# A softmax attention stage in which the row maxima run six steps ahead of the scores that use them, instead of eight

## The chip, the cores and the metric

The kernel runs on one core of one Trainium2 chip. The metric is the device time of one execution in microseconds (us), lower is better. Engines are named as in the profile: PE is TensorE's matmuls, PEld its weight loads, DVE is VectorE, ACT is ScalarE, POOL is GpSimd, SP is SyncE, which here only issues transfers (SPq is its queue).

## What is computed

Six sublayers over 8 batches of 512 tokens with 128 features: a mixture of 8 experts, softmax attention with rotary position codes, the same mixture again, a mixture of 16 experts with a capacity, linear attention, and the 16-expert mixture again. The change lies in the softmax attention alone:

```python
q = _apply_rope((x @ Wq.T + bq).reshape(B, L, H, hd), cos, sin)    # B=8, L=512, H=16, hd=8
k = _apply_rope((x @ Wk.T + bk).reshape(B, L, H, hd), cos, sin)
v = (x @ Wv.T + bv).reshape(B, L, H, hd)
scores = jnp.einsum('bqhd,bkhd->bhqk', q, k) / np.sqrt(hd)
attn = jax.nn.softmax(scores, axis=-1)
out = jnp.einsum('bhqk,bkhd->bqhd', attn, v).reshape(B, L, D)
return out @ Wo.T + bo
```

## The kernel before

Every engine has its own program, written out by hand; engines meet only through semaphores, and each engine takes its instructions in order. In the attention stage all programs run over the same list of steps `(G, j)`. A group `G` is four heads of one batch, so a batch `b` has four groups (`g = G % 4`, called below the first to the fourth group of a batch) and there are 32 groups. A step `j` of a group is one head; the loops run from `G = 4 - EARLY` to `G = GROUPS + LATE`, four steps for each group, and a table of conditions in the function `step` of every engine says what it does in a step.

**The work of one step on PE** (`step`, L1375), in this order: two of the four score matmuls of head `j` of group `G` (`scores`, L1303; each gives 128 keys by 512 queries); four matmuls that weigh the values with the exponentials of the group before (`weigh`, L1328); the third score matmul; in some steps one piece of other work of the batches around it; the fourth score matmul; and two pairs of matmuls that compute plain scores with the queries on the partitions, only so that their maximum over the keys can be taken (`maxima`, L1313 and L1315). The other pieces are the projections of a later batch (`turn_front` L1285, `project_front` L1291, `values_front` L1296), the turn and the projection of attention outputs (`turn_values` L1341, `turn_out` L1347, `project` L1353) and the routing of an earlier batch for the next mixture (`turn_rows` L1362, `route_logits` L1368).

**The way of a maximum.** DVE reduces each pair of such matmuls to 128x2 row maxima (`maxima`, L1936). After the fourth head of a group it makes the negated maxima in three short instructions (`negmax`, L1945 to L1947). PE turns them with one small matmul into PSUM bank 7 (`negmax`, L1335), ACT copies the result to SBUF (`negmax`, L985), and SP writes it by two small transfers into two extra rows of the queries' operand (`max_rows`, L602). The score matmuls of that group (L1303) wait for these rows (`max_rows_in`): the maximum is subtracted inside the matmul, and ACT then only takes exponentials (`exp`, L972). The maxima of a group are computed two groups, that is eight steps, before its scores (`AHEAD = 2`): in step `(G, j)` those of head `j` of group `G + 2`. DVE makes the negated maxima of `G + 2` at the end of step `(G, 3)`; PE turns them at the end of step `(G + 1, 0)`; ACT copies them in step `(G + 1, 1)`.

**Bank 7** is shared by all the pieces that go between (`negmax` too). PE keeps in `read` the semaphore that says that the bank was last read, and waits for it before the next piece that writes there.

**SP's order.** For each group SP issues the loads of the group three ahead (`load`, L593 to L596), then the maxima rows of the next group, and in the first group of a batch then the rows of the mixture's outputs that a batch two ahead needs (`fetch`, L432), a clearing transfer (L474) and the storing of the rotated queries and keys (`store`, L563 and L567):

```python
                        load(G + 3)
                    if 0 <= G + 1 < GROUPS:
                        max_rows(G + 1)
                    if g == 0 and 2 <= b + 2 < NG:
                        fetch(L - 1, b + 2)
```

`max_rows(G + 1)` begins with a wait for ACT's copy. DVE uses the fetched rows in `combine_front` (L1880, which calls `gather`, L1596), whose first half stands at the end of step 1 of a batch's first group, and its second half before the maxima of step 1 of the second group, together with statistics (L1586). In step 1 of the third group `residual` (L1965, L1968, L1586) stands before DVE's maxima, in the fourth group one `rope` (L1919) in each step. `normalised` (L1954, L1957) stands between the two maxima of every step 1, and PE's `turn_values` at the end of step 1.

Of the kernel before, what the change touches and what calls it, by code (L numbers as in the profile page):

```python
# [56 lines left out]
GROUPS = NG * 4  # L57
QK_RING = 4
HI_RING = 3
AHEAD = 2  # L60
V_RING = 3
EARLY = 8
LATE = 16
# [66 lines left out]
def build(nc, x_in, cst_in, w_in, ex0_in, ex1_in, out):  # L130
# [5 lines left out]
    with ctx:  # L136
# [301 lines left out]
        def batch(n):  # L438
            return 0 <= n < NG
# [399 lines left out]
        def _(act):  # L839
# [86 lines left out]
            def attention(L):  # L926
                def front_rows(b):
                    act.wait_ge(s_tr, rows0(L) + b + 1)
                    act.activation(XT[:, 0, :], bank(7), ACT.Copy).then_inc(s_xt, 1)

                def first_parts():
                    act.wait_ge(s_v0, 1)
                    act.activation(LN[:, 8, 0:GT], LN[:, 6, 0:GT], ACT.Sqrt).then_inc(s_d0, 1)
                    front_rows(0)
                    for w in range(2):
                        act.wait_ge(s_rot0, w + 1)
                        act.activation(QP[:, 0, w, :], QF[:, w, :], ACT.Copy).then_inc(s_hi0, 1)
                        act.wait_ge(s_r10, w + 1)
                        act.activation(QP[:, 1, w, :], QR[:, w, :], ACT.Copy).then_inc(s_mid0, 1)

                def high_part(b):
                    act.wait_ge(s_rot, b)
                    act.wait_ge(s_qd, STORES * b)
                    act.activation(QP[:, 0], QF[:, :, :], ACT.Copy).then_inc(s_hi, 1)

                def middle_part(b):
                    act.wait_ge(s_r1, b)
                    act.activation(QP[:, 1], QR[:, :, :], ACT.Copy).then_inc(s_mid, 1)

                def batch_rows(r, n=7):  # L950
                    act.wait_ge(s_tr2, r + 1)
                    act.activation(XT[:, 1, :], bank(n), ACT.Copy).then_inc(s_xt2, 1)

                def ranks(r, n=7):
                    act.wait_ge(s_rank, NG * ffn_of(L + 1) + r + 1)
                    act.activation(RKB[:, r % 2, :], bank(n, 0, GT * E0), ACT.Copy).then_inc(s_rk, 1)

                def last_deviation():
                    cols = slice((NG - 1) * GT, NG * GT)
                    act.wait_ge(s_v7, 1)  # L960
                    act.activation(LN[:, 8, cols], LN[:, 6, cols], ACT.Sqrt).then_inc(s_d7, 1)

                def last_rows():
                    rows = XRB[:, (NG - 1) % 2]
                    act.wait_ge(s_xs2, NG)
                    act.activation(rows[:, 1, :, 0:D], rows[:, 0, :, 0:D], ACT.Copy).then_inc(s_row, 1)

                def exp(G, j, k):
                    act.wait_ge(s_e, 16 * G + 4 * j + k + 1)
                    if k == 0 and j == 0 and G >= 2:  # L970
                        act.wait_ge(s_av, G - 1)
                    act.activation(PT[:, G % 2, j, k, :], bank(4 + k % 2),  # L972
                                   ACT.Exp, scale=float(1.0 / np.sqrt(HD))).then_inc(s_exp, 1)

                def values(G):
                    act.wait_ge(s_av, G + 1)
                    if G > 0:
                        act.wait_ge(s_tp, G)
                    act.activation(OT[:, :], bank(6), ACT.Copy).then_inc(s_ot, 1)  # L979

                def negmax(G):
                    act.wait_ge(s_nmp, G + 1)
                    if G > 0:
                        act.wait_ge(s_nmi[(G - 1) % QK_RING], 32 * ((G - 1) // QK_RING + 1))
                    act.activation(NMT[0:32, :], bank(7, 0, P)[0:32, :], ACT.Copy).then_inc(s_nmt, 1)  # L985

                def out_rows(b):
                    act.wait_ge(s_ap, b + 1)
                    act.activation(AT[:, :], bank(7), ACT.Copy).then_inc(s_at, 1)

                def step(G, j):
                    b, g = G // 4, G % 4
                    has_e = 0 <= G < GROUPS
                    if has_e:
                        exp(G, j, 0)
                    if j == 0 and g == 2 and batch(b - 1):
                        out_rows(b - 1)
                    if j == 1 and 0 <= G + 1 < GROUPS:
                        negmax(G + 1)
                    if has_e:  # L1000
                        exp(G, j, 1)
                    if j == 0 and g == 0 and batch(b - 3) and b - 3 != NG - 2:
                        ranks(b - 3)
                    if j == 1 and G == GROUPS:
                        batch_rows(NG - 2, 0)
                    if j == 0 and G == GROUPS + 1:
                        ranks(NG - 2, 2)
                    if j == 2 and G == GROUPS + 2:
                        last_deviation()
                    if j == 3 and g == 2 and batch(b + 2):  # L1010
                        front_rows(b + 2)
                    if has_e:
                        exp(G, j, 2)
                        exp(G, j, 3)
                    if j == 3 and 0 <= G - 1 < GROUPS:
                        values(G - 1)
                    if j == 2 and g == 1 and batch(b - 2) and b - 2 != NG - 2:
                        batch_rows(b - 2)
                        if b - 2 == NG - 1:
                            last_rows()  # L1020
                    if j == 0 and g == 0 and batch(b + 1) and b + 1 > 0:
                        high_part(b + 1)
                    if j == 1 and g == 0 and batch(b + 1) and b + 1 > 0:
                        middle_part(b + 1)

                first_parts()
                for G in range(4 - EARLY, GROUPS + LATE):
                    for j in range(4):
                        step(G, j)
# [111 lines left out]
        def _(pe):  # L1141
# [139 lines left out]
            def attention(L):  # L1281
# [24 lines left out]
                def maxima(G, j, w):  # L1306
                    n = 2 * j + w
                    head, a, r, z = n // GT, n % GT, G % QK_RING, G % HI_RING
                    if 8 * G + n < 2:
                        pe.wait_ge(s_rope, 4)  # L1310
                    if 8 * G + n >= 2:
                        pe.wait_ge(s_mr, 8 * G + n - 1)
                    pe.matmul(bank(2 * w), QS[0:HALF, r, head, P * a:P * a + P], KS[0:HALF, r, head, :],  # L1313
                              start=True, stop=True)
                    pe.matmul(bank(2 * w + 1), QH[HALF:P, z, head, P * a:P * a + P], KH[HALF:P, z, head, :],  # L1315
                              start=True, stop=True).then_inc(s_m, 1)
# [57 lines left out]

                def step(G, j, read):  # L1375
                    b, g = G // 4, G % 4
                    has_e, has_m, has_w = 0 <= G < GROUPS, 0 <= G + AHEAD < GROUPS, 0 <= G - 1 < GROUPS
                    if has_e:
                        if j == 0:
                            pe.wait_ge(s_nmi[G % QK_RING], 32 * (G // QK_RING + 1))  # L1380
# [10 lines left out]
                        route_ranks(NG - 2, 2)  # L1391
                    if has_e:
                        scores(G, j, 2)

                    if j == 1 and g == 0 and batch(b + 1):
                        pe.wait_ge(*read)
                        values_front(b + 1)
                        read = (s_va, b + 2)  # L1400
                    if j == 2 and g == 1 and batch(b - 2) and b - 2 != NG - 2:
                        pe.wait_ge(*read)
                        turn_rows(b - 2)
                        read = (s_xt2, b - 1)
# [16 lines left out]
                    if has_e:  # L1421
                        scores(G, j, 3)
                    if has_m:
                        H = G + AHEAD
                        if j == 0:
                            pe.wait_ge(s_st[H % QK_RING], LOADS * (H // QK_RING + 1))
                            pe.wait_ge(s_hi_in[H % HI_RING], LOADS * (H // HI_RING + 1))
                        maxima(H, j, 0)
                        maxima(H, j, 1)
                    if j == 0 and 0 <= G + 1 < GROUPS:  # L1430
                        pe.wait_ge(*read)
                        negmax(G + 1)
                        read = (s_nmt, G + 2)
                    if j == 1 and 0 <= G - 2 < GROUPS:
                        pe.wait_ge(*read)
                        turn_values(G - 2)
# [144 lines left out]
        def _(dve):  # L1581
# [295 lines left out]
            def attention(L):  # L1877
# [120 lines left out]

                def step(G, j):
                    b, g = G // 4, G % 4  # L2000
                    has_m = 0 <= G + AHEAD < GROUPS
                    if j == 1 and g == 0 and batch(b + 1):
                        values_front(b + 1)
                    if j == 1 and g == 1 and batch(b + 2):
# [12 lines left out]
                    if g == 3 and batch(b + 2):  # L2017
                        rope(b + 2, j)
                    if has_m:
                        maxima(G + AHEAD, j, 0)  # L2020
                    if j == 1 and 0 <= G - 2 < GROUPS:
                        normalised(G - 2)
                    if has_m:
                        maxima(G + AHEAD, j, 1)
                    if j == 3 and has_m:
                        negmax(G + AHEAD)
                    if j == 1 and g == 0 and batch(b + 2):
                        combine_front(b + 2, 0)
                    if j == 3 and g == 1 and batch(b - 2) and b - 2 != NG - 2:
# [166 lines left out]
```

## Time and profile before

| | |
|---|---|
| median of 3 runs | 1547.53 us (1543.95 to 1551.39) |
| the profiled execution, its own time | 1546.1 us |
| its span, first to last instruction | 1544.3 us |
| busy in the span: PE, DVE, ACT, POOL | 1183.1, 827.8, 733.6, 728.8 us |
| first and last maxima (DVE L1936) | start at 303.1 and 740.6 us |
| first and last scores (PE L1303) | start at 322.9 and 764.4 us |

The attention stage fills the span from about 300 to 765 us. A row of the timeline gives the start, the time the work took, the engine, the line, the operation and what it writes and reads; in square brackets the idle time of the engine just before it and what ended it.

### The profile page before, as it was taken

The page shows a single profiled execution, that of the slowest core. Times are in us where ns is not written, and L with a number is a line of the kernel's source. Part 1 is how long each engine was busy: PE and PEld are TensorE (multiplying, and loading weights), DVE is VectorE, ACT ScalarE, POOL GpSimd, SP SyncE. Part 2 cuts the span into 40 slices and gives each one's busy share as a digit, 9 for nine tenths or more (in the row PEclk, how much of TensorE's full clock was granted, in tenths as well). Part 3 has the DMA queues.
Part 4 walks back from the last instruction along what each step waited for, and adds up shares of the span by engine and source line. Part 5 has one row for each costly group of instructions (what it writes and reads, how often), then busy time and mean ns, then how long its engine had stood idle before and what let it go on. Part 6 is the DMA issues. An engine that isn't in the chain of part 4 may idle for free.

```text
span 1544.3 us, 23273 instructions
## 1 busy us (share of the span) xinstructions
PE 1183.1 (77%) x7328; PEld 786.7 (51%) x7328; DVE 827.8 (54%) x2695; ACT 733.6 (48%) x1492; POOL 728.8 (47%) x968
## 2 busy tenths in 40 slices
PE   3229997389899999999818999519999656459994
PEld 3229996122223232322317988417898545448884
DVE  7602221598999998989431266542126476512224
ACT  3214443147777777677614455314444555324441
POOL 3785444021323535544363457763554166535543
PEclk9999999579999999999958999759999877679998
DMA  9237774443553553442026777433567130125586
GB/s 283 82 109 222 223 213 154 135 130 98 163 155 98 162 150 90 124 142 59 5 82 194 235 234 231 141 113 124 176 209 232 34 117 31 35 86 177 176 249 200
DMA packets 164073, 226.83 MB, mean 147 GB/s; under 512 B 20656, under 2 KB 123440, under 8 KB 163952
## 3 DMA queue, kind: packets, MB, share of 16 engines
q1 hardware_dynamic: 125488, 177.19, 39.1%
q0 software_dynamic: 18304, 37.65, 7.0%
q10 hardware_dynamic: 20160, 10.50, 2.3%
q8 instruction: 60, 0.98, 0.3%
q14 instruction: 61, 0.50, 0.1%
HBM read 152.81 MB, written 72.20 MB: 146 GB/s over the span
## 4 chain that ended last, share of the span: by engine, by line
PE 49%; DVE 21%; DMA 11%; POOL 8%; issue 6%; SPq 3%; ACT 2%; POOLq 0%; DVEq 0%; ACTq 0%
PE PS L1228 15%; PE PS L1238 15%; DVE arena L1936 7%; DMA arena<-dispatched 6%; POOL dispatched L643 5%; PE PS L1328 3%; PE PS L1303 3%; PE PS L1218 2%; DVE BST L1586 2%; PE PS L1291 2%; DMA YC<-expert_out 2%; PE PS L1313 1%; DMA qk_products<-arena 1%; DVE X L1596 1%; ACT arena L972 1%
## 5 line engine op out<-in xcount | busy, mean ns | idle before, releaser
L898 ACT ACTIVATE arena<-PS,arena 128x256 f32<-128x256 f32 (+1 forms) x568 | 268.5, 497 | 403.4 <-PE PS L1228 397.6
L668 POOL DMA_INDIRECT expert_out<-arena x316 | 303.1, 959 | 327.0 <-issue 242.0
L972 ACT ACTIVATE arena<-PS 128x512 f32<-128x512 f32 x512 | 286.0, 595 | 128.6 <-PE PS L1303 127.3
L1238 PEld LDWEIGHTS PS<-arena 128*128 128x128 f32 x2528 | 303.5, 192 | 16.7 <-issue 3.7
L1936 DVE TENSOR_REDUCE arena<-PS 128x2 f32<-128x1024 f32 x256 | 301.9, 1217 | 15.0 <-PE PS L1315 14.6
L1238 PE MATMUL PS<-arena 128*128 128x128 f32 x2528 | 305.8, 275 | 3.1 <-DVE arena L1802 3.1
L1228 PE MATMUL PS<-arena 128*128 128x256 f32 (+1 forms) x1136 | 304.3, 412 | 0.0
L1802 DVE TENSOR_TENSOR arena<-PS,arena 128x256 f32<-128x256 f32 (+1 forms) x142 | 64.4, 453 | 390.2 <-PE PS L1238 390.2
L1228 PEld LDWEIGHTS PS<-arena 128*128 128x128 f32 x1136 | 209.2, 194 | 45.3 <-issue 3.6
L643 POOL DMA_INDIRECT dispatched<-arena x192 | 185.9, 968 | 81.8 <-issue 59.9
L1303 PE MATMUL PS<-arena 96*128 96x512 bf16 x512 | 169.6, 386 | 9.1 <-DMA arena<-arena 3.8
L1218 PE MATMUL PS<-CST,arena 128*128 128x128 f32 x316 | 62.1, 288 | 120.7 <-DMA arena<-dispatched 113.8
L1328 PE MATMUL PS<-arena 128*9 128x512 f32 x1024 | 133.5, 594 | 2.1 <-ACT arena L979 1.7
L1303 PEld LDWEIGHTS PS<-arena 96*128 96x128 bf16 x512 | 45.2, 98 | 158.2 <-ACT arena L972 132.1
L1792 DVE COPY arena<-PS 128x256 f32<-128x256 f32 (+1 forms) x142 | 63.6, 448 | 103.3 <-PE PS L1218 102.7
L1313 PE MATMUL PS<-arena 64*128 64x512 bf16 x256 | 84.8, 395 | 32.7 <-DMA arena<-qk_products 18.2
L1218 PEld LDWEIGHTS PS<-CST,arena 128*128 128x128 f32 x316 | 39.0, 147 | 129.5 <-issue 68.3
L1596 DVE SCALAR_TENSOR_TENSOR X<-YC,GATE,X 128x128 f32<-128x128 f32 x256 | 73.7, 349 | 24.3 <-DMA YC<-expert_out 23.5
L1315 PE MATMUL PS<-arena 64*128 64x512 bf16 x256 | 84.8, 395 | 0.0
L824 POOL DMA_INDIRECT dispatched<-arena x64 | 63.1, 986 | 21.4 <-issue 17.1
L1313 PEld LDWEIGHTS PS<-arena 64*128 64x128 bf16 x256 | 18.4, 94 | 99.3 <-DVE arena L1936 48.3
L760 POOL TENSOR_TENSOR LN<-BST 128x4 f32<-128x4 f32 x14 | 2.9, 206 | 139.0 <-DVE BST L1586 138.9
(247 smaller groups left out, 1243.6 us busy)
## 6 DMA issues: line engine op xcount, KB each, us to landing
arena<-experts SPq DMA_DIRECT2D x142, 578.0 KB
qk_products<-arena SPq DMA_DIRECT2D x48, 384.0 KB, 4.0
arena<-qk_products SPq DMA_DIRECT2D x64, 288.0 KB
arena<-dispatched SPq DMA_DIRECT2D x110, 129.0 KB, 2.8
dispatched<-FILL SPq DMA_DIRECT2D x32, 322.5 KB, 6.6
YC<-expert_out SPq DMA_DIRECT2D x36, 256.0 KB, 3.3
arena<-qk_products SPq DMA_DIRECT2D x64, 128.0 KB, 5.0
YC<-expert_out ACTq DMA_DIRECT2D x28, 256.0 KB, 4.8
```

The source lines that it names most:

```text
L643: pool.indirect_dma_start(buffer_of(L), bass.IndirectOffsetOnAxis(ap=SLOT[:, k, t:t + 1], axis=0), XR[:, k, t, :], None).then_inc(s_disp, 16)
L668: pool.indirect_dma_start(YK, bass.IndirectOffsetOnAxis(ap=ID[:, s:s + 1], axis=0), YS[:, s, :], None).then_inc(s_yo[r], 16)
L898: act.activation(HT[:, tau % PAIR, q, 0:S * P], hidden_chunk(S, q), func, bias=WE[:, r, 2 * DFF + q:2 * DFF + q + 1]).then_inc(s_g, 1)
L972: act.activation(PT[:, G % 2, j, k, :], bank(4 + k % 2), ACT.Exp, scale=float(1.0 / np.sqrt(HD))).then_inc(s_exp, 1)
L1218: mm = pe.transpose(bank(4, P * s, P * s + P), XP[:, r, s, 0:D], ident)
L1228: pe.matmul(hidden_chunk(size(f, tau), q), WE[:, r, q * P:q * P + P], XPT[:, tau % PAIR, 0:N], start=True, stop=True).then_inc(s_h, 1)
L1238: mm = pe.matmul(bank(6, P * s, P * s + P), HT[:, tau % PAIR, q, P * s:P * s + P], WE[:, r, DFF + q * D:DFF + q * D + D], start=(q == 0), ...
L1303: pe.matmul(bank(4 + k % 2), KS[0:STACK, G % QK_RING, j, P * k:P * k + P], QS[0:STACK, G % QK_RING, j, :], start=True, stop=True).then_inc ...
L1313: pe.matmul(bank(2 * w), QS[0:HALF, r, head, P * a:P * a + P], KS[0:HALF, r, head, :], start=True, stop=True)
L1328: mm = pe.matmul(bank(6)[32 * j:32 * j + HD + 1, :], VA[:, G // 4 % V_RING * GT + k, G % 4 * 4 + j, :], PT[:, G % 2, j, k, :], start=(k == ...
L1596: ins = dve.scalar_tensor_tensor(out=X[:, t, :], in0=YC[:, b % 2, k, j, :], scalar=GATE[:, k, t:t + 1], in1=X[:, t, :], op0=ALU.mult, op1= ...
L1936: dve.tensor_reduce(MX[:, G % 2, head:4:2, a], PS[:, 1024 * w:1024 * w + 1024].rearrange("p (a b) -> p a b", a=2), AX_X, ALU.max).then_inc ...
```

## The change

The maxima run six steps ahead: in step `(G, j)` PE and DVE take the head that stands six steps later in the list, so steps 0 and 1 take heads 2 and 3 of group `G + 1`, and steps 2 and 3 take heads 0 and 1 of group `G + 2`. The negated maxima of `G + 1` are now made by DVE at the end of step `(G, 1)`, turned by PE in step `(G, 2)` after the third score matmul, and copied by ACT in step 2 after its second exponential. SP's program and POOL's are the same text as before.

```diff
-AHEAD = 2
+LEAD = 6
 # ACT, step(G, j)
-                    if j == 1 and 0 <= G + 1 < GROUPS:
-                        negmax(G + 1)
                     if has_e:
                         exp(G, j, 1)
+                    if j == 2 and 0 <= G + 1 < GROUPS:
+                        negmax(G + 1)
 # PE, step(G, j, read)
+                    H, h = divmod(4 * G + j + LEAD, 4)
+                    has_m = 0 <= H < GROUPS
...
                     if has_e:
                         scores(G, j, 2)
+                    if j == 2 and 0 <= G + 1 < GROUPS:
+                        pe.wait_ge(*read)
+                        negmax(G + 1)
+                        read = (s_nmt, G + 2)
...
                     if has_m:
-                        H = G + AHEAD
-                        if j == 0:
+                        if h == 0:
                             pe.wait_ge(s_st[H % QK_RING], LOADS * (H // QK_RING + 1))
                             pe.wait_ge(s_hi_in[H % HI_RING], LOADS * (H // HI_RING + 1))
-                        maxima(H, j, 0)
-                        maxima(H, j, 1)
-                    if j == 0 and 0 <= G + 1 < GROUPS:
-                        pe.wait_ge(*read)
-                        negmax(G + 1)
-                        read = (s_nmt, G + 2)
+                        maxima(H, h, 0)
+                        maxima(H, h, 1)
 # DVE, step(G, j)
                     if has_m:
-                        maxima(G + AHEAD, j, 0)
+                        maxima(H, h, 0)
                     if j == 1 and 0 <= G - 2 < GROUPS:
                         normalised(G - 2)
                     if has_m:
-                        maxima(G + AHEAD, j, 1)
-                    if j == 3 and has_m:
-                        negmax(G + AHEAD)
+                        maxima(H, h, 1)
+                    if h == 3 and has_m:
+                        negmax(H)
                     if j == 1 and g == 0 and batch(b + 2):
                         combine_front(b + 2, 0)
```

Where the instructions stand, in the order in which the built program issues them. The rows of the changed kernel carry its own line numbers, on PE the same as before and on DVE two lower. In square brackets are the semaphores that a row waits for: `negmax_ready` is DVE's negated maxima, `negmax_copied` ACT's copy, `max_done` DVE's reduction, `y_gathered` the fetched rows.

PE before, in the fourth group of a batch, from the end of step 0 to the fourth score matmul of step 1:

```order
L1313 MATMUL PS<-arena 128x512 [waits max_done]
L1315 MATMUL PS<-arena 128x512
L1335 MATMUL PS<-CST,arena 32x128 [waits negmax_ready,rope_read]
L1303 MATMUL PS<-arena 128x512 [waits exp_done] x2
L1328 MATMUL PS<-arena 9x512 x4
L1303 MATMUL PS<-arena 128x512 [waits exp_done]
L1291 MATMUL PS<-XT,WT 128x512 [waits negmax_copied]
L1303 MATMUL PS<-arena 128x512 [waits exp_done]
```

PE of the changed kernel, in the same group from the end of step 1 to the fourth score matmul of step 2:

```order
L1341 MATMUL PS<-CST,arena 128x128 [waits av_copied,rope_read]
L1341 MATMUL PS<-CST,arena 128x128 x3
L1303 MATMUL PS<-arena 128x512 [waits exp_done] x2
L1328 MATMUL PS<-arena 9x512 x4
L1303 MATMUL PS<-arena 128x512 [waits exp_done]
L1335 MATMUL PS<-CST,arena 32x128 [waits negmax_ready,av_normalised]
L1291 MATMUL PS<-XT,WT 128x512 [waits negmax_copied]
L1303 MATMUL PS<-arena 128x512 [waits exp_done]
```

The turning L1335 stood at the end of step 0, a whole step behind DVE's work on it and with four score and weighing rows before the next user of bank 7. It now stands in the middle of step 2, directly in front of that user (L1291, which waits for ACT's copy) and of the fourth score matmul.

DVE before, in the first group of a batch, step 1:

```order
L1927 TENSOR_TENSOR arena<-PS,WT 128x64x8 [waits av_done,projected]
L1936 TENSOR_REDUCE arena<-PS 128x2 [waits max_scores_done]
L1954 RECIPROCAL arena<-PS 128x16 [waits av_transposed]
L1957 TENSOR_TENSOR arena<-PS,arena 128x4x32 [waits dve_step]
L1936 TENSOR_REDUCE arena<-PS 128x2 [waits max_scores_done]
L1596 SCALAR_TENSOR_TENSOR X<-YC,GATE,X 128x128 [waits y_gathered1]
```

DVE of the changed kernel, the same step:

```order
L1925 TENSOR_TENSOR arena<-PS,WT 128x64x8 [waits av_done,projected]
L1934 TENSOR_REDUCE arena<-PS 128x2 [waits max_scores_done]
L1952 RECIPROCAL arena<-PS 128x16 [waits av_transposed]
L1955 TENSOR_TENSOR arena<-PS,arena 128x4x32 [waits dve_step]
L1934 TENSOR_REDUCE arena<-PS 128x2 [waits max_scores_done]
L1943 TENSOR_SCALAR arena<-arena 128x16 [waits negmax_transposed,max_done]
L1944 CAST arena<-arena 128x16 [waits dve_step]
L1945 SCALAR_TENSOR_TENSOR arena<-arena 128x16 [waits dve_step]
L1594 SCALAR_TENSOR_TENSOR X<-YC,GATE,X 128x128 [waits y_gathered1]
```

The three rows of the negated maxima stood at the end of step 3 of each group; they now end step 1, between the second reduction and the combination of the fetched rows.

## Rows read from the trace of the kernel before

**Rows 1.** The page: its span, and busy tenths and granted clock in 40 slices.
```profile
span 1544.3 us, 23273 instructions
PE   3229997389899999999818999519999656459994
DVE  7602221598999998989431266542126476512224
PEclk9999999579999999999958999759999877679998
```
**Rows 2.** Waits from 320 to 740 us: in total, times, longest.
```profile
PE PS L1313 <- DVE arena L1936: 11.7, 22, 1.2
```
**Rows 3.** The timeline, a batch's fourth group, steps 1 and 2.
```profile
483.04 0.39 PE L1315 MATMUL PS<-arena 64*128 64x512 bf16 x1
...
485.21 1.22 DVE L1936 TENSOR_REDUCE arena<-PS 128x2 f32<-128x1024 f32 x1
485.73 0.39 PE L1303 MATMUL PS<-arena 96*128 96x512 bf16 x1
...
485.96 1.02 PE L1291 MATMUL PS<-XT,WT 128*128 128x512 f32 x2
```
**Rows 4.** The timeline: negated maxima on DVE and their turning on PE.
```profile
493.52 0.17 DVE L1945 TENSOR_SCALAR arena<-arena 128x16 bf16<-128x16 f32 x1
...
493.94 0.18 DVE L1947 SCALAR_TENSOR_TENSOR arena<-arena 128x16 f32<-128x16 f32 x1
...
494.26 0.27 PE L1335 MATMUL PS<-CST,arena 128*32 128x128 f32 x1 [0.20 <-DVE arena L1947]
```
**Rows 5.** The timeline, a batch's first group, end of step 1 and step 2.
```profile
499.47 1.22 DVE L1936 TENSOR_REDUCE arena<-PS 128x2 f32<-128x1024 f32 x1
...
499.98 0.60 PE L1303 MATMUL PS<-arena 96*128 96x512 bf16 x2
```
**Rows 6.** The timeline, the second group, end of step 1 and step 2.
```profile
513.41 1.22 DVE L1936 TENSOR_REDUCE arena<-PS 128x2 f32<-128x1024 f32 x1
513.55 0.66 PE L1362 MATMUL PS<-CST,arena 128*128 128x128 f32 x4 [0.62 <-DVE arena L1957]
```
**Rows 7.** The timeline, the third group, end of step 1 and step 2.
```profile
528.49 1.22 DVE L1936 TENSOR_REDUCE arena<-PS 128x2 f32<-128x1024 f32 x1
528.63 0.66 PE L1285 MATMUL PS<-CST,XS 128*128 128x128 f32 x4 [0.85 <-DVE arena L1957]
```
**Rows 8.** The timeline, the first group: ACT's copy, the fetched rows' use, PE's maxima behind.
```profile
495.74 0.25 ACT L985 ACTIVATE arena<-PS 32x128 bf16<-32x128 f32 x1
...
501.18 1.14 DVE L1596 SCALAR_TENSOR_TENSOR X<-YC,GATE,X 128x128 f32<-128x128 f32 x4 [0.49 <-DMA YC<-expert_out]
...
503.63 0.39 PE L1313 MATMUL PS<-arena 64*128 64x512 bf16 x1 [0.18 <-DVE arena L1936]
...
504.76 0.39 PE L1313 MATMUL PS<-arena 64*128 64x512 bf16 x1 [0.74 <-DVE arena L1936]
```
**Rows 9.** Lines L1936 and L1303: duration ns min/median/max, first and last start.
```profile
L1936 DVE TENSOR_REDUCE arena<-PS x256: 1206/1216/1227, 303.1 to 740.6; 128x2 f32<-128x1024 f32 x128
...
L1303 PE MATMUL PS<-arena x512: 376/381/634, 322.9 to 764.4; 96*128 96x512 bf16 x171
```
**Rows 10.** Windows of 2 us: length, busy PE, PEld, DVE, ACT, POOL, PEclk, DMA, GB/s.
```profile
276.00:278.00 2.00, 1.11 (x4) 0.71 (x4) 0.24 (x1) 0.55 (x1) 0.00 (x0) 0.50 0.00 0
...
280.00:282.00 2.00, 2.00 (x5) 0.89 (x4) 1.03 (x2) 0.00 (x0) 0.00 (x0) 0.66 0.00 0
...
284.00:286.00 2.00, 0.29 (x3) 0.09 (x1) 1.97 (x4) 0.63 (x1) 0.00 (x0) 1.00 0.00 0
...
288.00:290.00 2.00, 0.00 (x0) 0.00 (x0) 1.25 (x2) 0.65 (x2) 0.00 (x0) 0.54 1.00 343
```
**Rows 11.** Line L602, the maxima rows' transfers: issue in ns, then landing.
```profile
L602 SPq DMA_DIRECT2D arena<-arena x64: 503/590/1347, 314.4 to 745.0; - x64
...
DMA to landing us min/median/max: 1.7/1.8/6.1
```

More of the change, by code:

```diff
@@ L1376, in step @@
                     b, g = G // 4, G % 4
-                    has_e, has_m, has_w = 0 <= G < GROUPS, 0 <= G + AHEAD < GROUPS, 0 <= G - 1 < GROUPS
+                    has_e, has_w = 0 <= G < GROUPS, 0 <= G - 1 < GROUPS
+                    H, h = divmod(4 * G + j + LEAD, 4)
+                    has_m = 0 <= H < GROUPS
                     if has_e:
@@ L2000, in step @@
                     b, g = G // 4, G % 4
-                    has_m = 0 <= G + AHEAD < GROUPS
+                    H, h = divmod(4 * G + j + LEAD, 4)
+                    has_m = 0 <= H < GROUPS
                     if j == 1 and g == 0 and batch(b + 1):
```

## The prediction

> **What bounds the kernel now.** I read the page first: in the slices from 300 to 765 us PE stands at 8 to 9 tenths, DVE at 6 to 9, and PE's clock is at full speed nearly throughout [rows 1]. So in the stage that changes two engines are almost full, and PE is the fuller one: whatever makes PE stand still there lengthens the stage, unless PE would have stood still anyway. The table of waits for the middle of the stage says how much of that there is: PE waited for DVE's reductions 22 times, 11.7 us in all, never over 1.2 us [rows 2]. Then the timeline, for the place where each of the two programs lets one engine wait for the other. Before the change the way of a maximum had a step or more to spare at each station; the question is what is left of that.
>
> The profiled execution took 1546.1 us, 1.8 us more than its span [rows 1] and 1.4 us less than the median of the three runs. The sum is made against 1546.1. A measurement of this kernel can tell about 0.5% (8 us) from no change.
>
> **Part 1: PE waits for the negated maxima.** In step 1 DVE has to reduce two pairs, divide between them, and make the negated maxima; PE asks for them in step 2 after its third score matmul. DVE's three instructions run from 493.52 to 494.12, so 0.60 us, and PE's turning follows 0.14 us later and takes 0.27 us [rows 4].
>
> Fourth group of a batch: DVE's second reduction ends at 485.21 + 1.22 = 486.43 [rows 3]; with 0.60 and 0.14 the turning can start at 487.17. PE's third score matmul ended at 485.73 + 0.39 = 486.12 [rows 3]. PE waits 1.05 us. It isn't done then: the next piece in this step, L1291, writes the same bank and now has to wait until ACT has copied it: 0.27 for the turning, 0.25 for the copy [rows 8], and 0.14 for each of the two hand-overs, 0.80 us in all, in which PE, taking its instructions in order, does nothing else. L1291 started at 485.96; now 487.17 + 0.80 = 487.97, **2.01 us later**.
>
> First group: reduction done at 499.47 + 1.22 = 500.69, turning at 501.43; the third score matmul ended at 499.98 + 0.38 = 500.36 [rows 5, 9]. No piece for bank 7 follows in this step, so the cost is **1.07 us**.
>
> Second group: DVE is late here, since the second half of the combination and its statistics stand before the maxima. Reduction done at 514.63, turning at 515.37, the next user of bank 7 (L1362) at 516.17 instead of 513.55 [rows 6]: **2.62 us**. Third group, where the residual stands before the maxima: 529.71, 530.45, 531.25 instead of 528.63 [rows 7]: **2.62 us**. In both the wait that PE had already (0.62 and 0.85 in those rows) is inside the old start time, so it isn't counted twice.
>
> How many: 8 first groups at 1.07 make 8.5. Of the second groups six carry a combination (6 x 2.62), two only a user of bank 7, taken as the fourth group's 2.01: 19.7. Seven third groups have a residual, one hasn't: 7 x 2.62 + 2.01 = 20.4. Of the fourth groups six have L1291 behind, one has nothing (6 x 2.01 + 1.06 = 13.1); the eighth lies ahead of the first scores. Together **+61.7 us**.
>
> **Part 2: DVE waits for the fetched rows.** Right behind the negated maxima of a first group DVE wants the rows that SP fetches, and SP issues that fetch only behind the maxima rows, for which it waits for ACT's copy. So DVE's next work now hangs on a copy that DVE's own last work sets off. The chain from the copy's start to the combination's start is in the trace: 495.74 to 501.18, 5.44 us, with DVE waiting for the transfer at its end [rows 8]. With the turning at 501.43, its end at 501.70 and the copy at 501.84, the combination starts at 507.28 instead of 501.18, 6.10 us later. Everything behind it on DVE moves along, and PE's next two pairs wait for DVE's reductions there already (0.18 and 0.74 [rows 8]), so PE loses all of it; 1.06 of it is in part 1. Six batches have such a fetch: 6 x 5.04 = **+30.2 us**. Nothing covers it: PE has less than one step of work that doesn't need DVE.
>
> **Part 3: fewer steps with only half of the work.** Before, the eight steps ahead of the first scores took 322.9 - 303.1 = 19.8 us (2.48 each), the steps with both 741.8 - 322.9 = 418.9 us (120 at 3.49), the eight behind the last maxima 764.4 - 741.8 = 22.6 us (2.83 each) [rows 9]. Two of each end become two full steps: 2 x 3.49 - 2 x 2.48 - 2 x 2.83 = **-3.6 us**. This is all that the shorter lead gives by itself.
>
> **Part 4: waits that go.** Of the 11.7 us of waits for reductions, 6 x 0.92 = 5.5 are those of part 2. After each new wait DVE has nothing left to catch up, so I let half of the other 6.2 go: **-3.1 us** (bounds 0 and -6.2).
>
> **Part 5: PE's clock.** In part 2 PE stands still for about 5 us. Windows of 2 us show what a pause did: PE's last matmul ended at about 284.3, and by 288.2 the granted clock had fallen from 1.00 to 0.50, that is from 2.4 to 1.2 GHz; after PE began at 276.9 the clock rose at about 281.4, 4.5 us later [rows 10]. 4.5 us at half the clock are worth 2.2 us of work. I charge it after the six long waits: 6 x 2.2 = **+13.2 us**. Bounds: nothing, or also after the 13 waits of the second and third groups, another 29. I take the six, since only they are longer than the 3.9 us after which the rows show a fall. The Trainium skill (TensorE: Matmul & The Clock Gate, section "HAM oscillation — how this bites in real kernels") says that matmul bursts separated by waits for data are throttled again in the waits, so that the transition is paid once in each round instead of once. By that rule the kernel would pay it in every batch, as the six here do, where without it the sum would end 13 us lower; the fall at 288.2 agrees.
>
> **What costs nothing.** ACT's copy moves behind its second exponential; ACT has nothing to do while PE waits. The maxima rows reach SBUF in time for the next group's first scores: two issues of 0.59 and a landing of 1.8 us [rows 11] are 3.0 us from the copy, and PE has a whole step of 3.49 before it needs them; without that cover the score matmul would wait the difference in each group. The loads of later groups get two steps more, and POOL's work is not moved.
>
> **Sum.** 61.7 + 30.2 - 3.6 - 3.1 + 13.2 = 98.4; 1546.1 + 98.4 = 1644.5, in round figures **1644 us**.
>
> **The rivals.**
> - *The wait isn't there.* Were DVE ahead of PE in step 1, the change would only shorten the ends and free PE of the old waits: -3.6 - 11.7, **1531 us**. It decides at 2.69 us: so long PE takes from the end of the first pair (483.43) to the end of its third score matmul (486.12), and DVE has to be done with two reductions, the division and the negated maxima within it. The reductions alone are 2 x 1.22 and the negated maxima 0.60 [rows 3, 4], so it speaks against itself. 4%.
> - *The fetch is hidden.* If the six batches find their rows landed, parts 2 and 5 fall away: **1601 us**. For it: the wait before was only 0.49 us [rows 8]. Against: the fetch's place behind ACT's copy in SP's queue has not moved, and the copy has. 17%.
> - *The clock falls in the shorter waits too.* The second and third groups pay 13 x 2.2 more: **1673 us**. For it: at 2.62 us and the wait that was there already PE pauses over 3 us; against: PE's turning lies in between. 20%.
> - *The maxima rows come late.* If their transfers land after 6.1 us, the longest of [rows 11], instead of 1.8, each group's first scores wait about 7.3 - 5.5 = 1.8 us behind what PE has to do meanwhile (a step and the rest of step 2, some 5.5): 31 x 1.8 = 56 more, **1700 us**. For it only one row's extreme. 4%.
>
> **How the numbers follow.** My forecast (parts 1 to 5) has 55%, the rivals 45%. The range reaches down past the hidden fetch, with the other half of part 4 and some 8 us less of part 1 if DVE comes to the second and third groups with less delay than before: 1590; and up past the clock rival with part of the late rows: 1690. Only the first rival is faster than by 0.5%, so 0.04; no change needs nearly all of part 1 and 2 to be absent, 0.02; the rest is slower.
>
> **What would show it.** Right: a wait of PE at L1335 for DVE's negated maxima 31 times, of 1 us in first groups and over 2 in second and third ones; new waits at L1285, L1291 and L1362 for ACT's copy of about 0.5 us; DVE waiting some 5 to 6 us for the fetched rows in each of six first groups, and PE for DVE two maxima later; PE's clock below 1.00 behind those; the first scores some 4 us nearer to the first maxima. Wrong: a stage no longer than before, PE's waits at L1335 under 0.5 us, DVE's waits for fetched rows still under 1 us, or a clock at 1.00 throughout.

## The result and the profile after

The changed kernel took 1669.11 us (median of 8 runs, 1667.86 to 1674.79), the kernel before 1549.43 us beside it (8 runs): a ratio of 1.0778, 95% interval 1.0756 to 1.0801. It is slower by about 120 us. The profiled execution has a span of 1666.0 us. Its page, to be read beside [rows 1]:

```profile
span 1666.0 us, 23273 instructions
...
PE   3249993587878787788884599962999865639995
...
DVE  7502224676767676677763125664222657532224
...
PEclk9999997689979898989987699985999977759998
```

The instructions are as many as before. In the attention stage PE has gone from 8 and 9 tenths to 7 and 8, DVE from 8 and 9 to 6 and 7, and PE's clock, at full speed nearly throughout before, now drops again and again. Both engines are less busy, so neither has become the bound: they wait for one another.

One window over the stage, from the start of the first score matmul to that of the last, of the kernel before (columns: length, then busy time of PE, PEld, DVE, ACT and POOL with their instructions, granted clock, DMA share, GB/s):

```profile
322.90:764.40 441.50, 408.30 (x2446) 123.62 (x2445) 384.18 (x673) 320.06 (x609) 170.08 (x327) 0.99 0.41 118
```

The same window of the changed kernel:

```profile
319.60:883.30 563.70, 458.45 (x2453) 123.68 (x2452) 392.17 (x677) 321.68 (x609) 170.01 (x327) 0.89 0.32 93
```

The stage is 122.2 us longer, which is all of the loss. It divides in two: PE was not busy for 563.7 - 458.5 = 105.2 us instead of 33.2, **72 us more waiting**; and nearly the same matmuls kept it busy for 458.5 us instead of 408.3, **50 us more, at a lower clock** (0.89 for 0.99; two more heads of maxima, eight short matmuls, lie inside the window). By the granted clock of the two traces, PE was at 1.2 GHz in this stage in 19 stretches, 126 us in all; before the change in one, of 7 us.

Where the waiting is, from the table of waits between 315 and 870 us of the changed kernel (total, times, longest), to be read beside [rows 2]; DVE's lines are two lower than before:

```profile
PE PS L1335 <- DVE arena L1945: 55.1, 31, 2.7
...
DVE X L1594 <- DMA YC<-expert_out: 35.6, 6, 6.1
...
PE PS L1313 <- DVE arena L1934: 30.4, 14, 4.9
...
PE PS L1291 <- ACT arena L985: 2.5, 7, 0.4
...
PE PS L1285 <- ACT arena L985: 2.1, 6, 0.4
PE PS L1362 <- ACT arena L985: 2.1, 6, 0.4
```

The turning (L1335) waits for the negated maxima in every group. The fetched rows stop DVE six times for almost 6 us each, and PE stands behind it at its maxima (L1313). The last three rows are the hand-over of bank 7 behind each turning. Before, in the middle of the stage, each of these came to less than 3 us in all, but for L1313.

The second group of a batch in the timeline of the changed kernel, to be read beside [rows 6]:

```profile
490.19 1.22 DVE L1934 TENSOR_REDUCE arena<-PS 128x2 f32<-128x1024 f32 x1
491.43 0.17 DVE L1943 TENSOR_SCALAR arena<-arena 128x16 bf16<-128x16 f32 x1
...
491.85 0.21 DVE L1945 SCALAR_TENSOR_TENSOR arena<-arena 128x16 f32<-128x16 f32 x1
492.21 0.37 PE L1335 MATMUL PS<-CST,arena 128*32 128x128 f32 x1 [2.22 <-DVE arena L1945]
492.62 0.27 ACT L985 ACTIVATE arena<-PS 32x128 bf16<-32x128 f32 x1 [3.02 <-PE PS L1335]
...
492.94 1.12 PE L1362 MATMUL PS<-CST,arena 128*128 128x128 f32 x4 [0.36 <-ACT arena L985]
```

PE waits 2.22 us for the negated maxima, then another 0.36 for ACT's copy. L1362 takes 1.12 us where it took 0.66: its clock has just fallen. The windows of 2 us around it show this (same columns as [rows 10]):

```profile
488.00:490.00 2.00, 1.99 (x14) 0.39 (x12) 1.97 (x7) 1.12 (x3) 1.08 (x6) 1.00 0.11 22
490.00:492.00 2.00, 0.00 (x0) 0.00 (x0) 1.90 (x5) 0.00 (x0) 1.67 (x5) 1.00 0.02 4
492.00:494.00 2.00, 1.44 (x6) 0.94 (x6) 0.06 (x1) 0.74 (x2) 0.64 (x4) 0.56 0.00 0
494.00:496.00 2.00, 2.00 (x8) 0.26 (x6) 0.94 (x1) 1.08 (x2) 0.00 (x0) 0.50 0.43 162
496.00:498.00 2.00, 2.00 (x9) 0.13 (x8) 2.00 (x5) 1.09 (x2) 0.00 (x0) 0.50 0.02 8
498.00:500.00 2.00, 2.00 (x13) 0.58 (x10) 0.88 (x3) 1.18 (x3) 0.00 (x0) 0.74 0.00 0
500.00:502.00 2.00, 2.00 (x16) 0.71 (x14) 1.92 (x2) 1.82 (x4) 0.00 (x0) 1.00 0.63 158
```

As the pause ended, at about 492.2, the clock went to 1.2 GHz; it came back at about 499: nearly 7 us in which PE did 8 or 9 instructions in a window for 14 to 16 at full speed.

The first group, to be read beside [rows 8]:

```profile
547.62 0.27 ACT L985 ACTIVATE arena<-PS 32x128 bf16<-32x128 f32 x1 [2.12 <-PE PS L1335]
...
547.91 1.17 SPq L602 DMA_DIRECT2D arena<-arena  x2
...
549.13 1.14 SPq L432 DMA_DIRECT2D YC<-expert_out  x2
...
553.22 1.14 DVE L1594 SCALAR_TENSOR_TENSOR X<-YC,GATE,X 128x128 f32<-128x128 f32 x4 [6.05 <-DMA YC<-expert_out]
...
555.68 0.61 PE L1313 MATMUL PS<-arena 64*128 64x512 bf16 x1 [4.87 <-DVE arena L1934]
...
556.80 0.60 PE L1313 MATMUL PS<-arena 64*128 64x512 bf16 x1 [0.52 <-DVE arena L1934]
```

SP issues the maxima rows behind ACT's copy, and the fetch (L432) behind them. From the copy to the combination it is 553.22 - 547.62 = 5.60 us (5.44 before), but DVE now stands idle for 6.05 us ahead of the combination instead of 0.49, and PE 4.87 us behind DVE instead of 0.18.

### The profile page after: what moved, and what is told of

It is laid out like the page before. It is cut to its first block, busy times and chain, and to the rows that moved or that the text cites. A ratio compares the mean times of both kernels' runs of the same rounds, so it can differ in the third digit from the quotient of the medians.

```text
span 1666.0 us, 23273 instructions
## 1 busy us (share of the span) xinstructions
PE 1235.1 (74%) x7328; PEld 790.0 (47%) x7328; DVE 831.0 (50%) x2695; ACT 735.5 (44%) x1492; POOL 729.3 (44%) x968
## 4 chain that ended last, share of the span: by engine, by line
PE 51%; DVE 22%; DMA 9%; POOL 7%; issue 6%; ACT 4%; SPq 2%; POOLq 0%; DVEq 0%; ACTq 0%
PE PS L1228 14%; PE PS L1238 14%; DVE arena L1934 7%; DMA arena<-dispatched 5%; PE PS L1328 5%; POOL dispatched L643 5%; PE PS L1303 5%; PE PS L1218 2%; DMA YC<-expert_out 2%; ACT arena L972 2%; PE PS L1313 2%; PE PS L1291 2%; DVE BST L1584 2%; DVE X L1594 1%; PE PS L1492 1%
## 5 line engine op out<-in xcount | busy, mean ns | idle before, releaser
L1303 PE MATMUL PS<-arena 96*128 96x512 bf16 x512 | 189.5, 421 | 10.7 <-ACT arena L972 4.2
L1328 PE MATMUL PS<-arena 128*9 128x512 f32 x1024 | 151.4, 668 | 2.2 <-ACT arena L979 1.9
L1303 PEld LDWEIGHTS PS<-arena 96*128 96x128 bf16 x512 | 44.5, 100 | 202.6 <-ACT arena L972 148.3
L1313 PE MATMUL PS<-arena 64*128 64x512 bf16 x256 | 88.9, 424 | 34.3 <-DVE arena L1934 32.4
L1315 PE MATMUL PS<-arena 64*128 64x512 bf16 x256 | 89.0, 424 | 0.0
L731 POOL TENSOR_TENSOR arena<-arena 128x1024 f32<-128x1024 f32 x7 | 16.5, 2357 | 151.7 <-DVE arena L1917 151.7
```

Of the source, the lines that this page charges most:

```text
L1303: pe.matmul(bank(4 + k % 2), KS[0:STACK, G % QK_RING, j, P * k:P * k + P], QS[0:STACK, G % QK_RING, j, :], start=True, stop=True).then_inc ...
L1328: mm = pe.matmul(bank(6)[32 * j:32 * j + HD + 1, :], VA[:, G // 4 % V_RING * GT + k, G % 4 * 4 + j, :], PT[:, G % 2, j, k, :], start=(k == ...
```

## The experiments

The theory: two waits, one for the negated maxima in each group and one for the fetched rows in each batch, and a lower clock behind both. The rivals: that one wait only hides the other; that the lower clock lies in time in which PE would have waited anyway; that the new place of turning and copy, not the shorter lead, is what costs. Times are medians; what is compared is the ratio to the kernel before in runs on the same chip. The last columns are from the profile of each, over its own stage from the first to the last score matmul, as above.

| kernel | us | ratio [95% interval] | stage us | PE busy | PE not busy | clock |
|---|---|---|---|---|---|---|
| before | 1549 to 1553 | 1 | 441.5 | 408.3 | 33.2 | 0.99 |
| changed | 1669.1 | 1.0778 [1.0756, 1.0801] | 563.7 | 458.5 | 105.2 | 0.89 |
| fetch first | 1631.2 | 1.0481 [1.0445, 1.0516] | 528.2 | 448.8 | 79.4 | 0.92 |
| fillers in the waits | 1644.4 | 1.0586 [1.0544, 1.0628] | 535.4 | 482.6 | 52.8 | 0.98 |
| fetch first and fillers | 1601.5 | 1.0313 [1.0281, 1.0346] | 501.2 | 458.8 | 42.4 | 0.98 |
| lead 8, new place | 1603.4 | 1.0311 [1.0285, 1.0337] | 498.3 | 433.2 | 65.1 | 0.93 |
| lead 7, new place, fetch first | 1575.3 | 1.0144 [1.0110, 1.0177] | 472.4 | 425.0 | 47.4 | 0.96 |
| lead 8, new place, fetch first | 1563.7 | 1.0074 [1.0049, 1.0099] | 459.2 | 418.8 | 40.4 | 0.98 |
| before, fetch first | 1551.1 | 0.9999 [0.9976, 1.0021] | 444.6 | 412.6 | 32.0 | 0.98 |

**The fetch first.** SP issues the fetch ahead of the maxima rows, so that it no longer hangs on ACT's copy.

```diff
+                    if g == 0 and 2 <= b + 2 < NG:
+                        fetch(L - 1, b + 2)
                     if 0 <= G + 1 < GROUPS:
                         max_rows(G + 1)
-                    if g == 0 and 2 <= b + 2 < NG:
-                        fetch(L - 1, b + 2)
```

> The changed kernel (1669 us) with SP issuing the fetch of the mixture's rows ahead of the maxima rows instead of behind them; nothing else differs. Theory (parts 2 and 5 of the prediction): VectorE's six waits for the fetched rows, 35.6 us in the changed kernel's trace, fall under 3 us in all, PE loses the 30 us that it stood behind them and part of the clock that fell there (13 to 25 us): 1614 to 1626 us. Rival (PE would stand still there for the negated maxima or for ScalarE anyway, so the fetch is only one of two waits side by side): within 8 us of 1669.

Measured 1631.2 us, ratio 1.0481: 38 us less between the two medians, 3.0% of the kernel before or 46 us between the two ratios; the stage of the profiled run is 35.5 us shorter. The time is 5 us above the theory's range in absolute terms (this chip ran the kernel before at 1553 us), and far from the rival. The waits of this kernel between 315 and 830 us:

```profile
PE PS L1335 <- DVE arena L1945: 53.8, 30, 2.7
...
PE PS L1313 <- DVE arena L1934: 0.9, 2, 0.6
```

DVE's waits for fetched rows have left the list, and PE's 30.4 us at L1313 have become 0.9; the wait at the turning has stayed as it was. So the two waits add up, and the six places behind the fetch held 29.5 us of PE's waiting. The clock had its part in them: PE's busy time fell from 458.5 to 448.8 us.

The same edit in the kernel before, as a control:

> The kernel before with the fetch issued ahead of the maxima rows: a control for the runs that contain this edit. Theory: VectorE's waits for fetched rows before were 0.4 to 0.7 us in five of six batches, so the edit is worth at most 3 us there: 1546 to 1551 us where before is 1549 to 1553, not to be told from no change. Rival (the edit is a gain of its own, and part of what it gave the changed kernel has nothing to do with the shorter lead): 1540 us or less.

Measured 1551.1 us, ratio 0.9999 [0.9976, 1.0021]: no difference. With a lead of eight and the old place the fetch came early enough; the edit repairs only what the change broke.

**Fillers in the waits.** Matmuls of constants into bank 7, which nobody reads, where PE waits.

```diff
+                def busy(n):
+                    for _ in range(n):
+                        pe.matmul(bank(7).rearrange("p (a b) -> p a b", b=P), before_bf[:, :],
+                                  ones_bf[:, :].unsqueeze(1).to_broadcast((P, GT, P)), start=True, stop=True)
...
                     if j == 2 and 0 <= G + 1 < GROUPS:
                         pe.wait_ge(*read)
+                        if has_e:
+                            busy(8 if g in (1, 2) and 0 < b < 6 else 4)
                         negmax(G + 1)
...
+                    if j == 3 and g == 0 and 0 <= b < 6:
+                        pe.wait_ge(*read)
+                        busy(18)
```

> The changed kernel with matmuls of constants (a triangular matrix by ones, written to bank 7, read by nobody) put where PE waits: four or eight of them ahead of each turning of the negated maxima, 18 ahead of the maxima pair behind the fetch in six groups. It adds about 60 us of matmul work that fits into waits of 55 and 30 us, and takes no wait away. Theory (the lower clock after the pauses costs 50 us: PE's busy time rose from 1183 to 1235 us for the same instructions): the granted clock in the stage goes back to nearly 1.00, score matmuls to a mean of 0.39 us or less, and the time falls by 30 to 45 us to 1624 to 1639 us. Rival (the clock's loss lies in time in which PE had to wait in any case): 1660 to 1675 us with the clock at 1.00. Second rival (the fillers do not keep the clock up): clock as before, time 1669 us or more.

Measured 1644.4 us, ratio 1.0586: more work, and less time, by 1.9% (30 us) between the ratios and by 25 us between the medians. The clock in the stage went from 0.89 to 0.98. The fillers' own row in the page of this run (count, then busy time in us and mean ns of one):

```profile
L1340 PE MATMUL PS<-ones_bf,before_bf 128*128 128x512 bf16 x272 | 66.2, 385 | 9.0 <-DVE arena L1965 9.0
```

Some 5 us of these 66.2 ran beside other matmuls. The other matmuls, the same as in the changed kernel, cover 421.8 us of the stage in the trace's timeline, 37 us less than the 458.5 there. What is left of the stage is 535.4 - 421.8 = 113.6 us, 8 more than the 105.2 us of waiting before: the fillers outlast the waits by that much. The difference of the two, 28 us, is by how much the stage is shorter. The gain is by the ratios at the lower end of what was expected, by the medians 5 us short of it. So the lower clock was on the path; it isn't hidden in waits.

The same with the fetch first and without the 18 fillers behind it:

> The changed kernel with the fetch ahead of the maxima rows (1631 us) and with four or eight matmuls of constants ahead of each turning, where PE waits 54 us in all. Theory (after the fetch is out of the way the rest over before, 78 us, is 54 us of waiting, 7 us of bank-7 hand-over and some 20 us of lower clock, which the fillers take away, less some 8 us by which they overshoot the wait): clock at 0.97 or more in the stage, 1608 to 1622 us. Rival (the lower clock lies in time in which PE would wait anyway): 1628 us or more with the clock up.

Measured 1601.5 us, ratio 1.0313, below the range: 1.7% (26 us) less than with the fetch first alone, in spite of 164 more matmuls. Its stage, and the row of its fillers:

```profile
319.70:820.90 501.20, 458.83 (x2617) 137.86 (x2616) 392.06 (x677) 320.47 (x609) 169.51 (x327) 0.98 0.38 105
```

```profile
L1340 PE MATMUL PS<-ones_bf,before_bf 128*128 128x512 bf16 x164 | 40.6, 380 | 9.1 <-DVE arena L1962 9.1
```

PE executes 164 matmuls more than with the fetch first, which take 40.6 us, but is busy for only 10 us more (458.8 for 448.8), and the stage is 27 us shorter. With the fetch out of the way nearly all of PE's longer pauses are those at the turning, 2.7 us at most; the kernel paid at least these 27 us for the clock that they brought down.

**Lead 8 in the new place.** `LEAD = 8` in the changed kernel: the maxima run as early as before, but the turning and the copy stay in step 2, and SP's order is the old one.

> The old lead of eight steps with the new place of turning and copy (step 2) and SP's order as it was. Theory: no wait for the negated maxima; VectorE's wait for the fetched rows stays, since the fetch stands behind a copy that is now made one step later than VectorE wants the rows: five to six us in six groups, 30 us, plus the clock that falls behind it (13 to 25 us) and the hand-over of bank 7 (7 us): 1596 to 1610 us. Rival (the fetch is hidden once PE does not wait for the negated maxima): 1548 to 1556 us.

Measured 1603.4 us, ratio 1.0311, as the theory had it. Its waits between 315 and 830 us:

```profile
PE PS L1313 <- DVE arena L1934: 34.8, 18, 5.2
DVE X L1594 <- DMA YC<-expert_out: 32.4, 6, 5.7
...
PE PS L1335 <- DVE arena L1955: 8.5, 11, 0.9
```

Nobody waits for negated maxima any more, and the fetched rows stop DVE nearly as long as in the changed kernel (32.4 us for 35.6). So that loss comes from the later copy, not from the lead. L1335 now waits for L1955, the division that reads bank 7, and no longer for the negated maxima.

**Leads 7 and 8, new place, fetch first.** `LEAD = 7` or `LEAD = 8` in the changed kernel, with the edit of SP's order above.

> A lead of seven steps (the negated maxima are made at the end of step 0 and turned in step 2, as in the changed kernel) together with the fetch ahead of the maxima rows. Theory (what costs is that the maxima end less than one step before they are turned, and the fetch): PE's waits at the turning fall from 55 us to under 5, the clock stays at 1.00, the bank-7 hand-over of 0.4 us at 18 places stays: 1546 - 2 + 7, so 1546 to 1556 us. Rival (the new place of turning and copy in step 2 is itself what costs, by the bank, the exponentials behind the copy or late maxima rows): 1580 us or more although the waits at the turning are gone.

> The old lead of eight steps, the new place of turning and copy in step 2, and the fetch ahead of the maxima rows. Neither the wait for the negated maxima nor the one for the fetched rows is left. Theory (the place in step 2 has a price of its own, the bank-7 queue: the turning waits for the division of step 1, 11 us in the run with a lead of seven, the next piece waits for the copy, 7 us, and the clock falls now and then, 14 us at half rate or so): the same 20 to 25 us over before as with a lead of seven, 1568 to 1580 us. Rival (the 22 us of that run came from the lead of seven): 1560 us or less.

Measured 1575.3 us (ratio 1.0144) with a lead of seven: the waits for the negated maxima are gone, but it is 22 us over before, where the theory had allowed 10 and the rival had begun at 1580. Measured 1563.7 us (ratio 1.0074 [1.0049, 1.0099]) with a lead of eight: 12 us over before, between the two expectations, so both had half: by the ratios some 12 us belong to the new place and some 11 to the lead of seven. The waits of the lead of seven between 340 and 780 us:

```profile
PE PS L1335 <- DVE arena L1955: 11.4, 11, 1.3
PE PS L1341 <- DVE arena L1925: 4.4, 6, 0.7
...
PE PS L1341 <- DVE X L1963: 4.2, 5, 1.3
```

and of the lead of eight:

```profile
PE PS L1335 <- DVE arena L1955: 8.3, 11, 0.9
PE PS L1303 <- DMA arena<-arena: 7.1, 6, 2.2
...
PE PS L1341 <- DVE X L1963: 1.4, 3, 1.0
```

Both pay at bank 7 (L1335 behind the division, and the copy's hand-over of 6.3 us behind it), and the lead of eight has 3.3 us more at maxima rows (7.1 for 3.8 before). That this comes from the copy's later step is not shown: the lead of seven, with the same step, has 4.2. With a lead of seven DVE makes its negated maxima just ahead of its pieces of step 1, and L1341, which waits for these (L1925 and L1963), has 8.6 us in this table; with a lead of eight L1925 is not in PE's list at all. The two stages differ by 7.0 us of waiting and 6.2 us of busy time (clock 0.96 and 0.98). That DVE's order in step 1 makes this difference fits, but it wasn't tried by itself. The clock with a lead of seven, in three windows of 2 us:

```profile
460.00:462.00 2.00, 0.74 (x6) 0.19 (x2) 1.97 (x5) 0.18 (x1) 1.41 (x8) 1.00 0.49 113
462.00:464.00 2.00, 1.64 (x10) 0.62 (x9) 0.90 (x1) 1.19 (x3) 1.67 (x5) 0.76 0.86 258
464.00:466.00 2.00, 2.00 (x10) 0.26 (x10) 1.90 (x2) 1.58 (x4) 0.28 (x2) 0.50 0.74 225
```

In this kernel PE waited only 1.25 us for the division and 0.36 us for the copy, with 0.28 us of turning between, and the clock fell all the same.

No version was faster than the kernel before.

## Why the prediction was right, and which term of it was too small

The forecast was 1644 us with a range of 1590 to 1690 and slower at 94%; measured were 1669 us. The direction, the two waits and their places came as written; two terms did not hold, the ends and above all the clock. That the sum missed by only 25 us is in part luck, as is shown below. One reading was off as well, without a term that hangs on it: in the stage [rows 1] have DVE at 8 and 9 tenths, not at 6 to 9.

- **Part 1, the turning waits (+61.7).** Measured: 55.1 us at L1335 in 31 groups, longest 2.7, and 6.7 us of hand-over at L1285, L1291 and L1362, 61.8 in all; about 6.8 us of the old waits at L1285 and L1362 are gone, so some 55 net. About a tenth too high, and the prediction's own sum shows why: where a piece for bank 7 follows, it charged the turning's 0.27 us as new, though before PE did the same turning at the end of step 0. In 22 groups that is 5.9 us.
- **Part 2, the fetched rows (+30.2).** DVE waited 5.9 us in each of six batches, as worked out (6 us later than before). PE lost a fifth less: 29.5 us at L1313, from the run with the fetch first, less the 5.5 that were there before (by the prediction's count), so 24. The run with the fetch first shows the cause; the one with a lead of eight shows that it is the copy's later step.
- **Part 3, the ends (-3.6).** From the first maxima to the first scores 319.6 - 301.6 = 18.0 us (19.8 before), from the start of the last maxima to the last scores 883.3 - 862.8 = 20.5 (23.8 before). The ends are shorter by 1.8 and 3.3 us, where the forecast took off 5.0 and 5.7, and the two steps that became full cost 2 x 3.49 = 7.0 by its own figures. So no gain is left (7.0 - 5.1 = +1.9). The prediction worked these terms out from a trace without the new waits, and let the one turning that lies ahead of the first scores cost nothing. In the changed kernel PE waits 3.25 us there, and 2.71 us in the steps behind the last maxima (the two rows below the list). Without these two waits the ends are shorter by 1.8 + 3.25 = 5.05 and 3.3 + 2.71 = 6.0 us, near what was forecast. The second wait is in part 1 as well, the first in no part. That the waits are all of the miss is worked out from these rows and was not tried by itself.
- **Part 4, waits that go (-3.1).** Apart from the six places L1313 kept 0.9 of 6.2 us (the 0.9 from the run with the fetch first): -5.3, within its bounds.
- **Part 5, the clock (+13.2).** This is the term that was mis-sized. PE's busy time rose by 50.2 us for nearly the same instructions, and the fillers took back 37 of it. The prediction charged six pauses only, "since only they are longer than the 3.9 us after which the rows show a fall", and that step failed. The clock fell behind five of the six long pauses each by itself (the first falls into the opening, where the clock was low for 20 us), but also behind 12 pauses of 2.2 to 2.75 us ahead of the turning, and the fillers showed that this time was lost: at least 27 us with the fetch out of the way. The price of one fall was nearer: 2.2 us were charged, and 50.2 us in 19 stretches, one of which was there before, are some 2.8. (PE began at 276.30 by the timeline, not at 276.9, so the rise that the prediction read came 5.1 us later, not 4.5.) The rival that had the clock fall in the second and third groups too, at 1673 us with 20%, is the one that came true, beside the forecast's other parts.

The two turnings of part 3, in the timeline of the changed kernel:

```profile
313.32 0.37 PE L1335 MATMUL PS<-CST,arena 128*32 128x128 f32 x1 [3.25 <-DVE arena L1945]
...
864.75 0.37 PE L1335 MATMUL PS<-CST,arena 128*32 128x128 f32 x1 [2.71 <-DVE arena L1945]
```

The trace of the kernel before already held a fall without any long pause, which the prediction did not use (windows of 1 us, same columns as [rows 10]):

```profile
322.00:323.00 1.00, 0.43 (x3) 0.20 (x4) 1.00 (x2) 0.00 (x0) 0.00 (x0) 1.00 0.02 4
323.00:324.00 1.00, 0.53 (x3) 0.04 (x2) 1.00 (x2) 0.68 (x2) 0.75 (x1) 1.00 0.00 0
324.00:325.00 1.00, 0.90 (x4) 0.26 (x4) 1.00 (x2) 1.00 (x3) 1.00 (x1) 1.00 0.00 0
325.00:326.00 1.00, 0.60 (x4) 0.10 (x2) 0.90 (x5) 0.86 (x2) 0.59 (x1) 0.86 0.00 0
326.00:327.00 1.00, 0.79 (x3) 0.28 (x3) 1.00 (x2) 0.68 (x1) 0.24 (x1) 0.50 0.00 0
```

The clock fell there at about 325.7, and PE's longest pause in the 6 us ahead of it was 0.74 us.

The measured terms close. The waits, 55 + 24 - 5.3 = 74 us, are near the 72 us by which PE's time not busy grew in the stage, and with the 50 us of busy time they make 124 of the stage's 122. The luck: the clock came to 37 us more than was charged, while parts 1, 2 and 4 were some 15 us too high against it; these errors have nothing to do with one another, and with the three parts right the sum would have been some 15 us further off.

The Trainium skill (TensorE: Matmul & The Clock Gate, section "HAM oscillation — how this bites in real kernels") describes a kernel in which waits of some 3 to 5 us for transfers, between bursts of matmuls, throttled the clock in every round. In this case's trace the pauses behind the fetched rows agree (4.87 us in the rows above), and the clock fell behind shorter waits too, as that of 2.22 us.

The rivals that fell: that DVE would be ahead of PE (31 waits at L1335 say no), that the fetch is hidden (six waits of 5.9 us), and that the maxima rows come late (1.8 us at L1303 in the changed kernel).

## What to carry to other kernels

A hand-over that crosses four engines has to be counted from its last producer to its first consumer at every station, and for every queue that it passes: here shortening the lead by two steps was forecast to give 3.6 us, of which nothing was found, and the same edit made PE wait for DVE in each group and DVE, through SP's queue, for a copy that its own work sets off. When two nearly full engines are made to wait for each other, count the clock too: here 72 us more of waiting, much of it in pauses of two to three microseconds, came with 50 us more of busy time at a lower clock. A filler that does nothing useful is a cheap way to measure that part.

## What the runs showed of the hardware that was not expected

The granted clock fell to 1.2 GHz behind a wait of 2.22 us, and with a lead of seven behind waits of 1.25 and 0.36 us with one short matmul between, while the one fall in the rows that the prediction used came after 3.9 us without a matmul; in the kernel before it also fell once, at 325.7 us, behind pauses of at most 0.74 us. Behind the wait of 2.22 us it came back only some 7 us later, although PE was busy nearly without a break. Matmuls of constants in the pauses held the clock at 0.98 in the mean over the stage (0.89 and 0.92 without them) and shortened the kernel by 30 and 26 us between the ratios.
